# A decoder block on one core: another order of recurrence, inverses and copies in the finishing loop, and row statistics taken ahead of the first choice of experts

**Trace summary.** The page is one execution under the profiler, slowest core; times in us unless marked ns, Lnnn a source line. Parts: engine busy times, 40 slices in busy tenths (PEclk is TensorE's granted clock), DMA queues, the critical chain, the costliest instruction groups (busy, mean ns, idle before and its releaser), DMA issues.

```text
span 1190.1 us, 13265 instructions
## 1 busy us (share of the span) xinstructions
PE 938.0 (79%) x4444; PEld 448.8 (38%) x4444; DVE 795.6 (67%) x1463; ACT 612.3 (51%) x1011; POOL 308.9 (26%) x288
## 2 busy tenths in 40 slices
PE   5712655533237899989989998998999899999997
PEld 1211323211113344434534443453444345444443
DVE  5597988867796877677677767767776865852111
ACT  1256898655546555564465556446555624442220
POOL 2007554102202132223213312321331232121120
PEclk9955678756657999999999999999999899999999
DMA  9955553341201011200200020021001001000000
GB/s 333 371 147 168 177 168 117 138 152 54 76 13 36 18 37 55 81 7 1 89 18 1 19 89 1 1 72 35 1 18 46 9 1 54 19 1 28 8 1 36
DMA packets 49331, 80.16 MB, mean 67 GB/s; under 512 B 13877, under 2 KB 15029, under 8 KB 49264
## 3 DMA queue, kind: packets, MB, share of 16 engines
q1 hardware_dynamic: 41456, 66.68, 16.7%
q0 software_dynamic: 7808, 12.64, 3.7%
HBM read 75.06 MB, written 14.71 MB: 75 GB/s over the span
## 4 chain that ended last, share of the span: by engine, by line
PE 31%; DVE 21%; ACT 15%; issue 10%; POOL 1%; DVEq 0%; ACTq 0%; POOLq 0%
PE psum L1625 5%; PE psum L1623 5%; PE psum L1624 5%; PE psum L1607 4%; PE psum L1608 4%; PE psum L1610 4%; DVE hidden L1233 3%; PE psum L1643 2%; ACT L1435 2%; ACT silu L1435 2%; DVE sum_v L1192 2%; DVE shared_u L1250 2%; DVE shared_factors L1257 2%; ACT shared_u L1457 1%; PE psum L1565 1%
## 5 line engine op out<-in xcount | busy, mean ns | idle before, releaser
L1607 PE MATMUL psum<-xh,w_gu_h 128*128 128x512 f16 x704 | 272.3, 387 | 37.2 <-DVE hidden L1233 33.9
L1608 PE MATMUL psum<-xlo,w_gu_h 128*128 128x512 f16 x704 | 271.9, 386 | 0.0
L1132 POOL TENSOR_TENSOR middle<-hidden,middle 128x512 f16<-128x512 f32 x88 | 112.8, 1281 | 392.0 <-ACT middle L1439 392.0
L1610 PE MATMUL psum<-xh,w_gu_l 128*128 128x512 f16 x704 | 183.1, 383 | 0.0
L1233 DVE SCALAR_TENSOR_TENSOR hidden<-psum,kd,silu 128x512 f32<-128x512 f32 x88 | 65.6, 745 | 155.9 <-ACT silu L1435 155.8
L1439 ACT ACTIVATE middle<-hidden 128x512 f16<-128x512 f32 x88 | 55.5, 630 | 187.4 <-DVE hidden L1233 187.4
L1623 PE MATMUL psum<-w_d,middle 128*128 128x512 f16 x352 | 133.4, 379 | 0.0
L1624 PE MATMUL psum<-w_d,middle 128*128 128x512 bf16 x352 | 133.4, 379 | 0.0
L1625 PE MATMUL psum<-w_d,middle 128*128 128x512 f16 x352 | 133.4, 379 | 0.0
L1607 PEld LDWEIGHTS psum<-xh,w_gu_h 128*128 128x128 f16 x704 | 69.8, 99 | 128.9 <-DVE hidden L1233 45.1
L1610 PEld LDWEIGHTS psum<-xh,w_gu_l 128*128 128x128 bf16 x704 | 69.6, 99 | 85.8 <-issue 4.7
(11 more groups left out here) (312 smaller groups left out, 1718.8 us busy)
## 6 DMA issues: line engine op xcount, KB each, us to landing
arena<-in_x SPq DMA_DIRECT2D x8, 1024.0 KB, 9.9
vT<-in_ctx SPq DMA_DIRECT2D x32, 256.0 KB, 3.1
out<-hidden SPq DMA_DIRECT2D x32, 256.0 KB, 2.1
arena<-in_xT SPq DMA_DIRECT2D x6, 1024.0 KB, 10.9
slot_rows<-arena SPq DMA_DIRECT2D x8, 768.0 KB, 4.4
x_ring<-in_x SPq DMA_DIRECT2D x6, 1024.0 KB, 5.7
w_d<-in_Wd SPq DMA_DIRECT2D x6, 512.0 KB, 13.9
w_d<-in_Wg SPq DMA_DIRECT2D x2, 1024.0 KB, 10.5
```

The source lines that it names most:

```text
L1132: pool.tensor_tensor(hl[:, j, :], h[:, j % 2, :], hh[:, j, :], ALU.subtract).then_inc(hl_ready, 1)
L1607: pe.matmul(bank(2 * b + n), p.w_gu_h[:, k, a], xh[:, k, :], start=(k == 0), stop=False)
L1608: pe.matmul(bank(2 * b + n), p.w_gu_h[:, k, a], xlo[:, k, :], start=False, stop=False)
L1610: mm = pe.matmul(bank(2 * b + n), p.w_gu_l[:, k, a], xh[:, k, :], start=False, stop=(k == KH - 1))
```

**Starting point.**

- time, median of 3 runs: 1189.09 us (1188.93 to 1189.97)
- profiled execution, its own time: 1191.85 us
- its span: 1190.1 us
- busy: TensorE / VectorE / ScalarE / GpSimd: 938.0 / 795.6 / 612.3 / 308.9 us
- granted TensorE clock, mean of the span: 0.89
- busy TensorE, 550 to 1040 us, seven stretches of 70 us: 65.0, 69.0, 65.2, 65.2, 67.5, 65.6, 68.0 us
- period of a full iteration (first exponentials at 595.75, 701.09, 806.43 us): 105.3 us

**Task.**

```python
x = x + mixture(layernorm(x))              # 8 experts, top 2 per token, ternary weights, plus a shared expert
x = x + wkv(decay, bonus, layernorm(x), ctx)   # recurrence over the 256 tokens of a sequence
x = x + ffn(layernorm(x))                  # FP4 weights, hidden size 1408, RMS norm on the result

# wkv, in a form without the running maximum: e = exp(k)
#   y_t = (sum_{s<t} e^{-(t-1-s) w} e_s v_s + e^{u} e_t v_t) / (the same sums without v)
# ffn:
#   h = silu(x @ Wg) * (x @ Wu);  y = h @ Wd;  out = y / rms(y)
```

**Patch.** In the first part `statistics` of groups 4 to 6 are issued ahead of `choose(0)` instead of behind `factors_of_norms(0)`; group 7 stays behind. In the finishing loop ScalarE's `gate` is split: the copy of a hidden tile to 16 bits (`take`) is issued one step later, behind the next step's silu. `inverses` move from steps 2 and 5 to 3 and 7, the quantising of the shared expert from steps 0 and 3 to 1 and 2, its normalising from 6 to 5. VectorE's scans, fills, quotients, adds and shared work are spread over other steps, and TensorE's `outputs`, `shared_q2T` and `shared_down` with them. No instruction is added or left out.

```diff
                 squares_of(0)
+                for g in range(R // 2, R - 1):
+                    statistics(g)
                 choose(0)
                 factors_of_norms(0)
-                for g in range(R // 2, R):
-                    statistics(g)
+                statistics(R - 1)
                 squares_of(1)
...
                             if step == 1:
                                 fill(w, 0)
                                 weighted(w, 1)
+                            if step == 2:
                                 scan(w, 1)
-                            if step == 2:
                                 fill(w, 1)
+                            if step == 3:
                                 weighted(w, 2)
                                 scan(w, 2)
-                            if step == 3:
                                 fill(w, 2)
                                 weighted(w, 3)
-                        if live(w):
-                            if step == 3:
+                            if step == 5:
                                 scan(w, 3)
-                            if step == 4:
+                                fill(w, 3)
+                            if step == 6:
                                 quotient(w, 0)
                                 quotient(w, 1)
-                            if step == 5:
-                                fill(w, 3)
-                            if step in (6, 7):
-                                add(w, step - 6)
-                            if step in (7, 8):
-                                quotient(w, step - 5)
-                            if step == 10:
-                                add(w, 2)
-                        if step in (5, 7) and live(s):
-                            shared_out(s, step - 5)
-                            shared_out(s, step - 4)
-                        if live(n):
+                        if step == 7 and live(n):
+                            gain(n)
+                        if step in (4, 7) and live(s):
+                            shared_out(s, 2 * (step // 7))
+                            shared_out(s, 2 * (step // 7) + 1)
+                        if live(w):
+                            if step == 7:
+                                add(w, 0)
+                                quotient(w, 2)
                             if step == 8:
-                                gain(n)
-                            if step == 9:
-                                factors_up(n)
+                                quotient(w, 3)
+                            if step in (9, 10):
+                                add(w, step - 8)
+                        if step == 9 and live(n):
+                            factors_up(n)
...
                     act.activation(silu[:, b, :], bank(2 * b), ACT.Silu,
                                    scale=p.kd[:, 2:3]).then_inc(silu_ready, 1)
+
+                def take(g, j):
+                    b = j % 2
                     act.wait_ge(h_ready, g * KI + j + 1)
                     wait(act, down_done, g * G)
                     act.activation(hh[:, j, :], h[:, b, :], ACT.Copy).then_inc(hh_ready, 1)
...
                             gate(f, step)
+                            if step:
+                                take(f, step - 1)
                         if live(w):
...
-                            if step == 2:
+                            if step == 3:
                                 inverses(w, (0, 1))
-                            if step == 5:
+                            if step == 7:
                                 inverses(w, (2, 3))
-                        if step == 0 and live(s):
+                        if step == 1 and live(s):
                             quantise_hidden(s)
-                        if step == 3 and live(s):
+                        if step == 2 and live(s):
                             shared_q2T(s)
-                        if step == 6 and live(n):
+                        if step == 5 and live(n):
                             for j in range(G):
                                 shared_normalise(n, j)
+                    if live(f):
+                        take(f, KI - 1)
...
-                            if step in (6, 7):
-                                outputs(w, step - 6)
-                            if step >= 9:
+                            if step >= 7:
                                 outputs(w, step - 7)
                         if live(s):
-                            if step == 3:
+                            if step == 2:
                                 shared_q2T(s)
-                            if step in (5, 7):
-                                shared_down(s, step - 5)
+                            if step in (4, 6):
                                 shared_down(s, step - 4)
+                                shared_down(s, step - 3)
```

**After the run.** Change in run time: -4.8%.

The changed kernel takes 1132.05 us (median of four runs, 1130.67 to 1132.1) against 1189.14 us before: the ratio is 0.9516, 95% interval 0.9499 to 0.9532, or 57 us less. That is faster, as forecast, but outside the range of 1145 to 1172.

What follows compares the result with a forecast made beforehand. The prediction took TensorE to set the pace in the finishing loop, waiting almost only for `hidden`. It summed 1189 - 29 (loop) - 6 (row statistics) = 1154 us, range 1145 to 1172.

Steps and rivals of the forecast that it cites:

- TensorE sets the pace in the loop, and waits almost only for `hidden`: Finishing loop: TensorE is busy 93 to 99%; its waits for `hidden` are 24.7 us in 520 us, 5.0 us per 105.3 us iteration.
- The copy held ScalarE until `hidden` was done: Finishing loop, ScalarE: it idles 4.92 us before its copy and only then begins the inverses; the change ends this hold.
- `hidden(2)` comes ahead of the scan of tile 1: Finishing loop, VectorE: scans stood in front of `hidden(2)`; the change puts it before the scan of tile 1; no separate size.
- The inverses start behind inputs that are ready, so a silu follows 7.9 us after the last, and that is no stall: Finishing loop, ScalarE: inverses follow a silu and a copy with old input; 0.7 + 0.6 + 6.6 = 7.9 us between silus, TensorE one step ahead.
- Seven iterations of 5.0 us, of which four fifths, 29 us, are kept: Finishing loop, iterations 0 to 6: 7 x 5.0 = 35 us can be saved; 29 us expected, since VectorE's step 3 is crowded.
- 5 to 6 us from the row statistics: First part, VectorE: twelve statistics, 7.2 us, fit the 11.48 us gap before the first choice; 5 to 6 us kept.
- Steps 3 and 7 of VectorE overrun and the end of the recurrence delays the down half, 1196 us: Finishing loop, strongest way to slower: late `hidden` and quotients delay transposes 1 us more per iteration than saved; slower: 0.03.

**Why the prediction was right in direction and too small.**

The main cause of the measured 57 us is the place of the inverses on ScalarE in the finishing loop. A pair of them takes 6.6 us with its table loads, and the first pair stood in a step where VectorE had not yet made the fill that it reads. ScalarE runs in program order, so it stood idle there, 4.92 us in one iteration (in front of the copy just ahead of the pair, and the fill was done only 2.4 us after that wait had ended), and the next silu, on which TensorE's banks depend, came late: 12.8 us after the last (814.09 to 826.91). In the changed kernel the silu behind the pair comes 7.8 us after the last. With the first pair of inverses put back into its old step, and all else changed, the kernel took 1171.01 us, 39 us more than the changed kernel's 1132.05. With ScalarE alone changed (the pairs one and two steps later, the copy one step later) the old kernel took 1147.16 us, 44 us less than its 1191.56; the copy moved alone gave 19 of these. What stays open: no run moved the inverses alone in the old kernel, none moved the second pair alone, and with the first pair put back part of the delay (1.0 of 4.1 us) is another copy that then stands between the pair and the silu.

The Trainium skill, page "PSUM — Partial Sum Buffer", section "Engine vs sequencer instructions", says that ScalarE's queue is a strict FIFO. The trace agrees: in one iteration before the change the matmuls that a silu reads were done at 818.9 us (TensorE's timeline), and the silu began at 826.91, right behind the copy that had waited 4.92 us and the pair of inverses.

Point by point:

- *TensorE sets the pace in the loop, and waits almost only for `hidden`.* Right (33.9 us in the loop, beside 3.0 us for the shared expert): with the waits gone the period of an iteration fell from 105.3 to 97.2 us, and the chain that ended last is 67% TensorE instead of 31%.
- *The copy held ScalarE until `hidden` was done.* Half right. The wait was there, but it covered most of another: with the copy moved alone the kernel came to 1170.38 us, 19 us less, and ScalarE then waited 4.13 us inside the inverses for the fill. With everything but the copy changed it took 1138.62 us. Behind all the rest the copy's move is worth 6.6 us.
- *`hidden(2)` comes ahead of the scan of tile 1.* Not a reason: with this scan alone put back the changed kernel took 1131.17 us instead of 1132.05, which is the same within what is measured, and TensorE had no wait for `hidden`.
- *The inverses start behind inputs that are ready, so a silu follows 7.9 us after the last, and that is no stall.* Right, and this turned out to be the main part of the gain: in the changed kernel's trace a silu follows 7.81 us after the last (778.46 to 786.27), and TensorE does not wait.
- *Seven iterations of 5.0 us, of which four fifths, 29 us, are kept.* This is the step that failed, in its size: the saving in the loop was forecast at 29 us and measured at about 51. By the traces the loop gave 52.7 us (first to last matmul 810.1 before and 757.4 us after), by the runs about 51 (57.1 less 5.8). Four parts of the sum were left out or cut. First, nothing stayed behind: all 33.9 us of the waits went, so the cut to four fifths was too careful; VectorE's step 3 was crowded, but no wait came of it. Second, a wait is counted from the shown end of the last matmul. Matmuls start 0.215 us apart and are shown 0.38 us long, so each of the 25 waits is 0.165 us longer than shown, 4.1 us. The Trainium skill, page "Perfetto Trace Analysis", section "Tensor Engine Instruction (MATMUL, LD_WEIGHTS)", says that the end of a matmul is an estimate; the rows agree, since the next matmul starts before the shown end. Third, TensorE ran at the lower clock after the long wait in most iterations, 9.2 us in all, described below. Fourth, in the down half of five iterations TensorE waited twice for the shared expert's quantised tiles, which ScalarE made late, behind its last copies: 0.96 us each, 4.8 us in all, a wait that the sum left out.
- *5 to 6 us from the row statistics.* Right: with them alone the kernel took 1183.84 us, 5.8 us less.
- *Steps 3 and 7 of VectorE overrun and the end of the recurrence delays the down half, 1196 us.* It did not come: the down half is shorter, not longer, 34.58 us instead of 35.54.

What the waits leave out can be read from two starts of matmuls. TensorE's timeline of iteration 3 in the kernel before, first gate-up and first down matmul:

```profile
690.28 0.38 PE L1607 MATMUL psum<-xh,w_gu_h 128*128 128x512 f16 x1
...
760.08 0.38 PE L1623 MATMUL psum<-w_d,middle 128*128 128x512 f16 x1
```

and after:

```profile
658.11 0.38 PE L1614 MATMUL psum<-xh,w_gu_h 128*128 128x512 f16 x1
...
720.76 0.38 PE L1630 MATMUL psum<-w_d,middle 128*128 128x512 f16 x1
```

That is 69.80 against 62.65 us, 7.15 us less, where the waits for `hidden` shown in this iteration are 4.8 us. And the count was to be had before: the up half of the last iteration, which holds no other work, needs 56.98 us for the same 264 matmuls in both kernels, and the small matmuls beside them could be added up.

The clock, in TensorE's timeline of the kernel before, iteration 3. Behind a wait of 3.39 us the matmuls start 0.22 us from each other, and then, a microsecond on, 0.43, half the speed:

```profile
723.26 0.39 PE L1607 MATMUL psum<-xh,w_gu_h 128*128 128x512 f16 x1 [3.39 <-DVE hidden L1233]
723.49 0.38 PE L1608 MATMUL psum<-xlo,w_gu_h 128*128 128x512 f16 x1
...
724.74 0.63 PE L1607 MATMUL psum<-xh,w_gu_h 128*128 128x512 f16 x1
725.17 0.63 PE L1608 MATMUL psum<-xlo,w_gu_h 128*128 128x512 f16 x1
725.60 1.91 PE L1610 MATMUL psum<-xh,w_gu_l 128*128 128x512 f16 x4
```

The granted clock of the stretch from 723 to 728 us is 0.66, and 1.00 in the stretch behind it: of its two levels TensorE had 1.2 GHz for some 3 us, and its matmuls took about 1.7 us more for it in this iteration. The iteration itself is hardly longer for it. In iteration 4 the clock stayed up behind the same wait, TensorE came to its next wait sooner and stood there 1.83 us instead of 0.39, and the up half took 69.64 us instead of 69.80:

```profile
743.65 0.39 PE L1607 MATMUL psum<-xh,w_gu_h 128*128 128x512 f16 x1 [0.39 <-DVE hidden L1233]
...
848.83 0.39 PE L1607 MATMUL psum<-xh,w_gu_h 128*128 128x512 f16 x1 [1.83 <-DVE hidden L1233]
```

So the slow matmuls stood where waiting would otherwise have stood: a count of the listed waits misses that time, but a clock that stayed up would have saved this iteration no more than 0.2 us.

**What to carry to other kernels.**

In a hand-placed pipeline, look on each in-order engine for instructions that wait for their input while the engine that sets the pace waits for something behind them; moving the waiting group to the step where its input is done was the part of the change that gave back most when it was undone (39 of 57 us), and no instruction was added for it. When one wait is taken away, look for the next one behind it on the same engine before counting the gain. Size the gain by the start-to-start time of the stage against a stage without the disturbance, not by the waits that the profile lists.

**What the runs showed of the hardware that was not expected.**

The same wait of TensorE is followed by half speed in some iterations and not in others. Behind 3.39 us matmuls ran at half speed in iterations 0, 1, 2, 3 and 5 of the kernel before, 1.4 to 2.8 us over in each, and not in iteration 4. With the first pair of inverses put back, half speed followed waits of 2.37 and 2.38 us in four of seven iterations. There it cost time in full: with the same two waits the up half took 68.85 us in iteration 2, where the clock fell, and 67.25 us in iterations 1, 3 and 4, where it did not. In the kernel before it cost almost nothing, as told above: 69.63 to 69.80 us in iterations 1 to 3, and 69.64 us in iteration 4 at the full clock. Nor does the length of the wait alone decide it: with the copy moved alone, half speed followed the wait of 2.28 us in iteration 5 (1.6 us over) but not the same wait in iterations 0 to 4. In that iteration 5 the matmuls are slow from the first one on:

```profile
913.59 0.61 PE L1614 MATMUL psum<-xh,w_gu_h 128*128 128x512 f16 x1 [2.28 <-DVE hidden L1233]
913.99 0.63 PE L1615 MATMUL psum<-xlo,w_gu_h 128*128 128x512 f16 x1
```
